# Transposed scores in three single PSUM banks, and a fourth side bank

**Profiler page.** The page is one execution under the profiler, slowest core; times in us unless marked ns, Lnnn a source line. Parts: engine busy times, 40 slices in busy tenths (PEclk is TensorE's granted clock), DMA queues, the critical chain, the costliest instruction groups (busy, mean ns, idle before and its releaser), DMA issues. The chain is left out here.

```text
span 1242.4 us, 23106 instructions
## 1 busy us (share of the span) xinstructions
PE 1200.8 (97%) x8418; PEld 898.8 (72%) x8418; DVE 803.0 (65%) x1682; ACT 707.7 (57%) x993; POOL 360.6 (29%) x282
## 2 busy tenths in 40 slices
PE   7789999999999999999999999999998998999996
PEld 7677777777777777777777777776564887778885
DVE  4566676777677676767776776777872743444443
ACT  4436666666666666666666666666666322334432
POOL 2103223323232332233222323311110552233333
PEclk8989999999999999999999999999999999999999
DMA  4686576667777876866677677655632956943332
GB/s 149 205 212 170 174 216 174 172 195 217 199 219 194 241 205 184 230 187 185 209 207 184 218 186 215 191 164 126 146 109 69 380 201 238 375 87 57 60 56 35
DMA packets 162284, 224.93 MB, mean 181 GB/s; under 512 B 65583, under 2 KB 132023, under 8 KB 162174
## 3 DMA queue, kind: packets, MB, share of 16 engines
q1 hardware_dynamic: 147998, 191.12, 54.2%
q0 software_dynamic: 9216, 16.46, 6.3%
q10 hardware_dynamic: 4960, 15.86, 3.3%
HBM read 128.40 MB, written 93.58 MB: 179 GB/s over the span
## 5 line engine op out<-in xcount | busy, mean ns | idle before, releaser
L781 DVE TENSOR_REDUCE mx<-side 128x1 f32<-128x400 f32 (+2 forms) x1024 | 534.7, 568 | 148.1 <-PE side L505 136.4
L607 ACT ACTIVATE prob<-st 128x1024 f32<-128x1024 f32 (+1 forms) x416 | 412.9, 1022 | 179.8 <-PE st L526 178.0
L505 PE MATMUL side<-kst,qst 96*128 96x400 f32 (+2 forms) x1024 | 326.7, 378 | 3.9 <-DVE mx L781 2.6
L505 PEld LDWEIGHTS side<-kst,qst 96*128 96x128 f32 x1024 | 187.4, 189 | 113.8 <-issue 42.0
L526 PE MATMUL st<-qst,kst 97*128 97x512 f32 (+1 forms) x832 | 264.6, 400 | 0.7 <-ACT prob L607 0.4
L538 PE MATMUL acc<-prob,v 128*32 128x256 f32 (+1 forms) x3328 | 208.1, 383 | 0.0
L526 PEld LDWEIGHTS st<-qst,kst 97*128 97x128 f32 (+1 forms) x832 | 148.1, 186 | 10.0 <-ACT prob L607 2.3
L814 POOL TENSOR_TENSOR clo<-raw,chi 128x768 fp32r<-128x768 f32 (+1 forms) x32 | 60.9, 1902 | 318.3 <-ACT chi L643 318.3
L538 PEld LDWEIGHTS acc<-prob,v 128*32 128x32 f32 (+1 forms) x3328 | 94.1, 109 | 80.2 <-issue 23.3
L1720 POOL DMA_INDIRECT out<-yg,rows_of x39 | 60.8, 1558 | 144.2 <-DMA out<-yg,rows_of 85.7
L820 POOL TENSOR_TENSOR flo<-fc,fhi 128x768 fp32r<-128x768 f32 (+1 forms) x26 | 49.9, 1919 | 180.1 <-ACT fhi L659 180.1
(11 more groups left out here) (198 smaller groups left out, 1674.9 us busy)
## 6 DMA issues: line engine op xcount, KB each, us to landing
kst<-parts_at SPq DMA_DIRECT2D x90, 400.2 KB, 5.9
parts_at<-parts SPq DMA_DIRECT2D x48, 384.0 KB, 6.7
wall<-w_at ACTq DMA_DIRECT2D x10, 1536.0 KB, 9.0
w_at<-piece_hi SPq DMA_DIRECT2D x27, 512.0 KB, 6.8
w_at<-piece SPq DMA_DIRECT2D x27, 512.0 KB, 5.9
v<-v_at SPq DMA_DIRECT2D x32, 408.0 KB
raw<-ctx_t SPq DMA_DIRECT2D x24, 384.0 KB, 5.7
piece<-gate_up SPq DMA_DIRECT2D x18, 512.0 KB, 5.1
```

The source lines that it names most:

```text
L505: pe.matmul(side[u.bank][:, 0:w], t.qst[0:96, pair, col * P:(col + 1) * P], t.kst[0:96, pair, o:o + w], start=True, stop=True).then_inc(si ...
L607: act.activation(prob[0:rows, s, :], st[(KT * g + s) % 2][0:rows, :], ACT.Exp, scale=float(DH) ** -0.5).then_inc(exp_done, 1)
L781: dve.tensor_reduce(mx[:, p % 2, hq, r:r + 1], side[u.bank][:, 0:ranges_of(p)[r][1]], AX.X, ALU.max)\
```

**Timings so far.**

- median of 3 runs: 1245.35 us (1244.98 to 1247.1)
- profiled execution: time, span: 1244.26 us, 1242.4 us
- granted TensorE clock, mean: 0.988
- busy, share of the span: PE, PEld, DVE, ACT, POOL: 97%, 72%, 65%, 57%, 29%
- busy from 400 to 500 us: PE, PEld, DVE, ACT: 99.38, 73.01, 71.64, 65.29 us
- reduction of a score (L781 on DVE): 1024, mean 568 ns
- exponential of a tile (L607 on ACT): 416, mean 1022 ns

**Computes.**

```python
sup = relu(sup_feat @ W_fc.T + b_fc)
ref = relu(ref_feat @ W_fc.T + b_fc)
q = (ref @ W_q.T + b_q).reshape(bs, N1, G, DG)
k = (sup @ W_k.T + b_k).reshape(bs, -1, G, DG)
aff = einsum('bqhd,bkhd->bhqk', q, k) * (1.0 / sqrt(DG))
p = softmax(aff, axis=-1)
out_h = einsum('bhqk,bkf->bhqf', p, sup)
...
x = x + attention(layernorm(x), ctx)
x = x + experts(layernorm(x))      # top 2 of 8, and a shared one
```

**Modification.** The two `st` tiles of two banks become three of one bank. Each matmul of 512 columns goes to the next of them, and has a wait and an increment of its own; ScalarE takes the exponential of each half by itself. Half n waits for the exponential of half n - 3. The bank that is left becomes a fourth `side` bank. What waited for a count of exponentials waits for twice the count. The assertion that a batch's units are a multiple of the banks is gone, since all batches are unrolled here.

```diff
-BANKS = 3
+BANKS = 4
+HALVES = 2
+ST_BANKS = 3
...
-assert UNITS % BANKS == 0, UNITS
...
-        st = [ctx.enter_context(nc.psum_tensor(f"st{i}", [P, 4 * NQ], F32)) for i in range(2)]
+        st = [ctx.enter_context(nc.psum_tensor(f"st{i}", [P, 2 * NQ], F32)) for i in range(ST_BANKS)]
...
         def pe_transposed_scores(pe, p, g, s):
             if s == 0:
                 pe.wait_ge(row_in, 16 * (p + 1))
-            after(pe, exp_done, KT * p + s - 1)
-            rows, into = key_rows(s), st[(KT * g + s) % 2]
-            for i in range(GP):
-                mm = pe.matmul(into[0:rows, i * 2 * NQ:(i + 1) * 2 * NQ],
-                               t.kst[0:97, GP * g + i, s * P:s * P + rows],
-                               t.qst[0:97, GP * g + i, :], start=True, stop=True)
-            mm.then_inc(st_full, 1)
+            rows = key_rows(s)
+            for i in range(HALVES):
+                n = HALVES * (KT * p + s) + i
+                after(pe, exp_done, n - ST_BANKS + 1)
+                pe.matmul(st[n % ST_BANKS][0:rows, :], t.kst[0:97, GP * g + i, s * P:s * P + rows],
+                          t.qst[0:97, GP * g + i, :], start=True, stop=True).then_inc(st_full, 1)
...
-            pe.wait_ge(exp_done, KT * p + kt + 1)
+            pe.wait_ge(exp_done, HALVES * (KT * p + kt + 1))
...
         def act_exp(act, p, g, s):
             rows = key_rows(s)
-            act.wait_ge(st_full, KT * p + s + 1)
+            n = HALVES * (KT * p + s)
             after(act, pv_done, KT * (p - 1) + s + 1)
...
-            act.activation(prob[0:rows, s, :], st[(KT * g + s) % 2][0:rows, :], ACT.Exp,
-                           scale=float(DH) ** -0.5).then_inc(exp_done, 1)
+            for i in range(HALVES):
+                act.wait_ge(st_full, n + i + 1)
+                act.activation(prob[0:rows, s, i * 2 * NQ:(i + 1) * 2 * NQ], st[(n + i) % ST_BANKS][0:rows, :], ACT.Exp,
+                               scale=float(DH) ** -0.5).then_inc(exp_done, 1)
...
-            sp.wait_ge(exp_done, KT * (LENT_FROM - 1) + 8)
+            sp.wait_ge(exp_done, HALVES * (KT * (LENT_FROM - 1) + 8))
```

**Estimate beforehand.** The prediction took the matrix engine as kept busy from 100 to 900 us, its own holes being what can be won. -27 - 3 + 16 = -14 us gave 1231 us, between 1208 and 1254 (faster 0.64).

**Outcome.** New time over old: 0.9902, so faster.

| | before | after |
|---|---|---|
| median | 1245.16 us (1244.8 to 1247.1, 4 runs) | 1232.34 us (1231.22 to 1235.81, 4 runs) |
| ratio | | 0.9902 (95% interval 0.9886 to 0.9917) |
| profiled execution: span, granted clock | 1242.4 us, 0.988 | 1229.4 us, 0.990 |

A forecast was written before the change was run, and what follows sets the result against it.

The forecast's parts named there:

- The side bank: Score matmuls' weight loads, 100 to 900 us: a fourth side bank removes about 65% of 41.9 us waits, -27 us; -3 us outside.
- the share of 65%: Part of the 41.9 us of side-bank waits taken away, as most are shorter than one reduction (mean 0.25 against 0.57 us).
- The price: On the scalar engine: longer exponentials and less slack make waits of about 0.25 us at two places in 32 phases, +16 us.
- two halves at +0.17 us a tile: Scalar engine: two 512-column exponentials take about 1.20 us against 1.023 us for 1024 columns, about 2.3 us a phase, mostly idle time.
- waits of 0.25 us for exponentials at two places a phase: Short steps: three tiles' exponentials need about 3.5 us, slack shrinks to one and a half tiles; over 32 phases +16 us.
- the prediction's counter-case: Three or four short steps a phase each hold the matrix engine 0.3 us, +33 us; side bank saves 15 us: about 1263 us; slower 0.26.

**Why the prediction was right.**

The main cause: the fourth bank for the units that ScalarE and VectorE take out (side bank) saves about 29 us, and the bank for transposed scores that pays for it (score bank) costs about 19 us. With the fourth side bank taken out of the changed kernel it took 1261.61 us instead of 1232.34 us; with a fourth score bank in addition, that is with three side banks, four score banks and the short exponentials, it took 1242.97 us, the same as before (1243.63 us, ratio 0.9993, interval 0.9983 to 1.0003). So with as many banks as before the exponentials of 512 columns neither cost nor bring anything. The side bank was priced with three score banks and the score bank with three side banks; four of each do not fit beside `acc`. The sum that was forecast, -14 us and 1231 us, met the measured 1232.34 us, in part by luck: in the price of the score bank two steps missed in opposite directions.

- **The side bank, forecast -27 us from 100 to 900 us and -3 us outside: right in kind and size.** Giving it back cost 25.6 us in the phases and 4.8 us in the start. The forecast took 65% of 41.9 us of waits that the profile put down to side banks, as most were shorter than a reduction. In fact nearly all of those went (0.6 us was left from 100 to 900 us), with about 19 us more that projections had waited under the name "issue" and that the forecast left out, and part of it returned as waits for exponentials. So the size came out right, but the share of 65% stood for something else than the reason given, and the hit has luck in it.
- **The price, forecast +16 us: right in size, wrong in two of its steps.** One score bank less cost 18.6 us (1242.97 to 1261.61 us), 16.7 us of it in the phases.
- **Step that missed: two halves at +0.17 us a tile.** The forecast added two single durations (0.60 us each). Back to back each half adds only 0.49 us: six took 3.04 us, against 2.87 us for three exponentials of 1024 columns, so that three tiles need 3.04 us and not the 3.5 us forecast, +0.05 us a tile ((3.04 - 0.60) / 5 x 2 = 0.98 us against (2.87 - 1.02) / 2 = 0.93 us). ScalarE's time for all exponentials rose by 23.9 us (412.9 to 436.8 us), where the step implied 71 us (416 x 0.17). The Trainium skill, "ScalarE: Activation LUTs", section "What ACT_TABLE_LOAD costs", gives 186 ns + 0.833 ns a column for an activation with immediate scale and bias, and says that back-to-back ones overlap by about 93 ns. That is an estimate of 0.61 us alone and 0.52 us in a row for 512 columns; the trace has 0.60 and 0.49 us, near to it, with an overlap of 0.11 us.
- **Step that missed: waits of 0.25 us for exponentials at two places a phase.** In the changed kernel there were 115 waits of 0.39 us from 100 to 900 us, some four a phase (a phase takes about 27 us, 839 us over 31 phases), near what the prediction's counter-case had taken (three or four of 0.3 us a phase), which made +33 us of them. But they did not add up to time. With three score and three side banks there were 38.2 us of them, and the phases were only 14.6 us longer than before, while the waits for reductions fell by 11.3 us. With half of each exponential left out, 31.5 us of them went and the kernel gained 8 us (1232.34 to 1224.23 us). That stalls replace each other is shown by the 17 us of waits for VectorE that came up in their place. All waits of weight loads together fell by 15.8 us there, still twice the time gained; why is not shown.
- **What was not seen:** the last phase has no scores to put between the transposed scores, and it took 33.7 us instead of 30.7 us, with three score banks whether the side banks were three or four (30.5 us with four single score banks). In it the weights of transposed scores waited 7.8 us for exponentials, against 2.3 us before.

The start gained since the first chunks' projections had stood before three side banks too, mostly under "issue" (12 of these 14 waits ended 0.114 to 0.117 us after ScalarE or VectorE had taken a bank out): from 39 us to the first turned row of maxima these lines of before (total, times, longest) came to 13.8 us, against 1.6 us after.

```profile
PEld side L468 <- issue: 10.4, 10, 1.5
PEld side L489 <- issue: 3.4, 4, 1.4
```

The first row of maxima was turned 7.9 us earlier (69.9 instead of 77.8 us), but the first transposed score started only 4.7 us earlier: TensorE stood still for 3.86 us just before it, until the DMA that brings the row of maxima into `qst` had landed. Issued at 72.09 us, it landed at 78.06 us, after 5.97 us; before, it had taken 1.86 us (79.57 to 81.43 us). The DMA engines were full from 75 to 80 us (share 1.05, against 0.12 before).

**What to carry to other kernels.**

Where one engine fills two pools of PSUM banks, price a bank in each by a run that takes just that bank away; here a side bank was worth 29 us and a score bank 19 us, and the exchange brought about the difference. Splitting a tile into single banks is what made the exchange possible, and with as many banks as before it cost nothing (ratio 0.9993): a second exponential of 512 columns in a row added 0.49 us and not 0.60 us, and ScalarE had idle time to take the rest (before, it was busy for 65.29 us from 400 to 500 us). Do not take a wait for time that can be won: a stall that is removed lets the engine run up against the next, and waits that a profile calls "issue" can be waits for a buffer. The Trainium skill, "Perfetto Trace Analysis", section "Optimization Strategy", says that the same gap coming back on the engine that should be saturated can mean too little SBUF or PSUM for the next tile; the waits for side banks, 94 of 0.25 us for reductions alone, were such gaps, and the fourth bank took them away.

**What was not expected of the hardware.**

Six exponentials of 512 columns in a row took 3.04 us and three of 1024 columns 2.87 us, though alone they take 0.60 and 1.02 us: cutting a tile's exponential in two cost ScalarE 0.05 us a tile and not 0.17 us.
